# Setup matmuls of an attention block's lead-in, placed behind the gram products of the next step

## The edit

The parts 1, 2 and 3 of TensorE's leftovers (query bound and the key matrix; key bias and one small product; value bias) move from the last slots of step t+2 to step t+3, just behind the gram and value products. Part 0 stays where it was, and so do the VectorE parts. Each entry of the list is (slot in the step, steps of lag, stage).

```diff
                 n, j = divmod(slot, ASLOTS)
                 if 0 <= n < QUADS:
                     scores(n, j)
-                projection(slot, [(3, 2, gram_values), (7, 1, since(1, xln_T)), (8, 3, scaled_T), (10, 6, keys), (10, 2, leftovers)])
+                projection(slot, [(3, 2, gram_values), (7, 1, since(1, xln_T)), (8, 3, scaled_T), (10, 6, keys), (10, 2, lambda t: leftovers(t) if t == 0 else None),
+                                  (4, 3, since(1, leftovers))])
                 k, rest = divmod(slot - WO_AT, 2)
```

## What the kernel has to compute

```python
c = einsum('bhsd,hld->bhsl', xh, Wdkv)                 # xh: layer-normed x by heads
c = (c - c.mean(-1)) * rsqrt(c.var(-1) + 1e-05) * ln_g + ln_b
absorbed = einsum('hij,hlj->hil', Wq, Wuk)
scores = einsum('bhsl,bhtl->bhst', einsum('bhsd,hdl->bhsl', xh, absorbed), c) / sqrt(128)
w = softmax(where(tril, scores, -inf))
oh = einsum('bhst,bhtd->bhsd', w, einsum('bhsl,hld->bhsd', c, Wuv))
out = einsum('bhsd,hed->bhse', oh, Wo_h) -> (b, s, 512) @ Wo.T + bo
```

## Baseline

| | before |
|---|---|
| time, median of 3 (lowest to highest) | 709.21 us (707.59 to 710.42) |
| the profiled execution: its own time, its span | 712.07 us, 710.3 us |
| mean granted TensorE clock | 0.979 of full speed |
| TensorE matmul busy | 657.8 us (93%) |
| VectorE busy | 353.9 us (50%) |
| ScalarE busy | 304.4 us (43%) |
| GpSimd busy | 319.9 us (45%) |
| chain that ended last | TensorE 81%, VectorE 9%, ScalarE 3%, issue 3%, DMA 2% |

### Its profile

How to read it: one execution, slowest core, us unless ns; L and a number is a source line. 1 busy time by engine, 2 the same in 40 slices (tenths; PEclk the granted TensorE clock), 3 DMA queues, 4 the chain that set the end, 5 groups by cost and what they waited for, 6 DMA issues and landing times.

```text
span 710.3 us, 12393 instructions
## 1 busy us (share of the span) xinstructions
PE 657.8 (93%) x4042; PEld 332.6 (47%) x4042; DVE 353.9 (50%) x748; ACT 304.4 (43%) x480; POOL 319.9 (45%) x436
## 2 busy tenths in 40 slices
PE   7676989998999999899998999999999999999995
PEld 6564445555544444443444444444444444444442
DVE  4774767775677888766354562322132221322222
ACT  3443566666565655565244351243203332043311
POOL 5663767776764555564163433233312332133321
PEclk9997999999999999999999999999999999999998
DMA  9434343233233223352023100100001000000001
GB/s 216 105 96 113 93 118 108 78 104 91 76 80 104 91 76 88 109 179 60 16 70 94 30 0 16 45 0 0 0 16 45 0 0 0 30 30 0 0 15 44
DMA packets 55628, 43.20 MB, mean 61 GB/s; under 512 B 31201, under 2 KB 45601, under 8 KB 55585
## 3 DMA queue, kind: packets, MB, share of 16 engines
q1 hardware_dynamic: 51072, 36.19, 18.4%
q0 software_dynamic: 3232, 6.29, 3.1%
q10 hardware_dynamic: 1280, 0.16, 0.2%
HBM read 26.77 MB, written 12.71 MB: 56 GB/s over the span
## 4 chain that ended last, share of the span: by engine, by line
PE 81%; DVE 9%; ACT 3%; issue 3%; DMA 2%; POOL 1%; SPq 0%; ACTq 0%; DVEq 0%; POOLq 0%
PE PS L1301 31%; PE PS L1327 16%; PE PS L1268 10%; PE PS L1280 7%; PE PS L1140 4%; PE PS L1223 3%; DVE rowmax L934 3%; PE PS L1241 2%; PE PS L1292 1%; PE PS L1225 1%; DVE REG_W L861 1%; PE PS L1107 1%; ACT REG_P L676 1%; PE PS L1244 1%; DMA REG_P<-in_L_attn_Wuv 1%
## 5 line engine op out<-in xcount | busy, mean ns | idle before, releaser
L1301 PE MATMUL PS<-OT,REG_W 128*128 (+1 forms) x1024 | 227.5, 381 | 0.0
L1301 PEld LDWEIGHTS PS<-OT,REG_W 128*128 (+1 forms) x1024 | 100.3, 98 | 126.2 <-issue 12.0
L676 ACT ACTIVATE REG_P<-PS,kscale 128x512 f32<-128x512 f32 x160 | 107.0, 689 | 86.7 <-PE PS L1241 52.4
L934 DVE TENSOR_REDUCE rowmax<-PS 128x1 f32<-128x512 f32 (+3 forms) x176 | 108.6, 631 | 66.7 <-PE PS L1225 66.4
L563 POOL TENSOR_TENSOR REG_P<-STK,REG_P 128x512 f32 (+1 forms) x64 | 74.0, 1157 | 129.1 <-ACT REG_P L707 129.1
L1038 DVE SCALAR_TENSOR_TENSOR STK<-PS,sup,STK 128x512 f32<-128x512 f32 x64 | 48.0, 750 | 118.8 <-PE PS L1301 111.2
L519 POOL TENSOR_SCALAR_AFFINE_SELECT REG_P<-REG_P 128x256 f32<-128x256 f32 (+1 forms) x160 | 59.7, 379 | 72.9 <-ACT REG_P L676 72.3
L707 ACT ACTIVATE REG_P<-STK 128x512 f32 (+1 forms) x64 | 40.1, 627 | 92.9 <-DVE STK L1038 92.9
L1223 PE MATMUL PS<-STK 96*128 96x512 f16 (+3 forms) x256 | 65.0, 305 | 9.1 <-DVE rowmax L934 4.4
L1280 PE MATMUL PS<-WoT,OT 128*128 128x512 f32 x128 | 64.8, 600 | 1.0 <-DVE REG_W L877 0.6
L1327 PE MATMUL PS<-STK,REG_P 128*128 128x512 f16 x256 | 57.9, 379 | 0.0
(11 more groups left out here) (154 smaller groups left out, 847.6 us busy)
## 6 DMA issues: line engine op xcount, KB each, us to landing
REG_W<-in_L_attn_x SPq DMA_DIRECT2D x32, 256.0 KB, 2.9
STK<-SX SPq DMA_DIRECT2D x48, 128.0 KB, 3.0
STK<-SK SPq DMA_DIRECT2D x48, 128.0 KB, 3.4
SX<-REG_W SPq DMA_DIRECT2D x16, 256.0 KB, 3.3
SK<-REG_W SPq DMA_DIRECT2D x16, 256.0 KB, 2.4
out_x<-WoT SPq DMA_DIRECT2D x16, 256.0 KB, 2.0
REG_W<-in_L_ffn_w_gate POOLq DMA_DIRECT2D x4, 512.0 KB, 3.4
REG_W<-in_L_ffn_w_up POOLq DMA_DIRECT2D x4, 512.0 KB, 3.5
```

What stands on the lines that cost most here:

```text
L676: act.activation(prob[:, n % 2, k, :], bank(2 + v % 2), ACT.Exp, scale=kscale[:, 2:3])\
L934: dve.tensor_reduce(rowmax[:, n % 2, heads[0]:heads[-1] + 1, s], PS[:, u % 2, 0:len(heads) * w].rearrange("p (i c) -> p i c", c=w), AX.X, ...
L1301: last = pe.matmul(bank(2 * m + u).rearrange("p (s t) -> p s t", t=P), w_gu[:, m, k, bass.ds(i * P, P)], x2T[:, bass.ds(c * GROUPS + k, 1) ...
```

## On the chip

The edit saved 0.83% of the run time.

| | before | after |
|---|---|---|
| time, median of 6 runs each | 709.22 us | 703.38 us |
| profiled execution: its own time, its span | 712.07 us, 710.3 us | 701.88 us, 700.1 us |
| first score product starts (profile) | 60.04 us | 49.52 us |
| from there to the end of the span | 650.3 us | 650.6 us |

The ratio is 0.9917 with a 95% interval of 0.9892 to 0.9942: 4.1 to 7.7 us faster, 5.84 us by the medians. By the two profiles all of it is made before the first score product; what follows takes as long as before.

The account below looks back on a forecast made before the run. VectorE was to limit the lead-in steps, and TensorE to set the pace afterwards. Savings of 3.85 us from three VectorE waits and 0.5 us from a fourth, 4.35 us, took 709.2 to about 704.9 us, range 702.5 to 708.2.

Parts of the forecast that it names:

- VectorE becomes the limit of these steps: Lead-in steps before the first score product: VectorE should find TensorE's moved group done, so its three waits, 3.85 us, go.
- The three waits before the multiplies: Lead-in: VectorE's idle times for gram products before its next multiply, 1.28 + 0.82 + 1.75 = 3.85 us, all to go.
- the fourth: End of the last lead-in step: VectorE's 1.16 us wait before tile 5's low part, of which 0.5 us should go.
- The way from the keys to the scores: First keys through memory to first scores: length unchanged, TensorE's 4.4 us wait for the stack staying, just earlier.
- A lead-in that ends earlier ends the kernel earlier: After the lead-in: TensorE sets the pace, 93% busy, so the kernel should end earlier by the same amount.
- The other side: Lead-in: moved groups get VectorE's results late and hold up the transposes about 2 us; 711.2 us, slower given 0.04.
- the waits of the engine whose order changes: Lead-in: TensorE's waits for VectorE's setup results before the three moved groups, 5.8 us together, taken as the gain's upper bound.

## Review

### Why the prediction was right

The prediction said 704.9 us, 4.35 us faster, because VectorE's waits for the gram products in the lead-in would go; measured were 703.38 against 709.22 us, 5.84 us faster (4.1 to 7.7).

**The main cause.** In the old order TensorE waited, at the end of each of three lead-in steps, for VectorE's setup results, and the next step's gram products stood behind that wait; VectorE then idled until those products came. With the gram products in front VectorE runs through. The stretch from its multiply of tile 1 to the first key product shrank from 23.61 us (the same within 0.01 us in three profiles) to 18.31 us, that is by 5.30 of the 5.84 us, and VectorE's idle time in it from 5.01 us to nothing. Moving one part at a time shows that the order does it: with the first part alone moved the idle time before tile 2's multiply (1.28 us) went, and with the last part alone moved that time stood unchanged, as did tile 3's (0.82 us), while the last two (1.75 and 1.16 us) went.

**VectorE becomes the limit of these steps: right.** With the moved matmuls left out of the old order altogether, the stretch was 17.99 us, 0.3 us below the change, and these 0.3 us are instructions of VectorE that got shorter (1.18 and 0.15 us instead of 1.43 and 0.21). The other reading, that TensorE's own moved work, some 4.6 us, would count too, would have needed about 14 us.

**The sum of the terms: one was too small.** The three waits before the multiplies were put at 3.85 us, and went whole. Of the fourth, the 1.16 us before the low part of tile 5, the prediction took 0.5 us; all of it went. That is 5.01 us. The last 0.3 us lie at the same four places, 0.06 to 0.09 us each: an instruction that need not wait starts a little before the listed end of the one ahead (after the change tile 2's multiply starts at 28.09 us, and the one ahead is listed from 28.00 for 0.15). The savings add step by step: with the last of the three parts moved alone the two earlier waits stood unchanged and the stretch was 20.54 us.

**The waits were not pure order.** The prediction took all of VectorE's waits for a matter of order. Those before tiles 2 and 3 were: the granted clock of 26 to 40 us was 1.00 before and after. In 40 to 46 us it was 0.72 in all three profiles of the kernel before and 1.00 after the change. At 0.72 the last part's products and tile 4's gram and value products took 4.41 us (4.42 and 4.41 in the other two profiles), against 2.79 us at 1.00 with the first part alone moved; the waits at tiles 4 and 5 were 1.75 and 1.16 us, against 0.42 and 0.86. So some 1.6 us of the 5.0 us (1.75 + 1.16 - 0.42 - 0.86) were matmuls at the lower level of 1.2 GHz. The change saved them too: some gram products of tiles 2 to 4 ran at the low level in all four profiles in which the last part stood in its old place, and none in the four in which it was moved or left out. Order alone is thus some 3.4 us of the 5.0; that the rest would go with it was not foreseen, and is luck. A higher clock over the whole execution (0.989 against 0.979 in the two first profiles) is not what the kernel gained by: with the moved matmuls left out it was 0.979 again, and the kernel was 3.8 to 7.1 us faster. The fall in 40 to 46 us came behind a 2.0 us wait of TensorE, but an equally long wait in the same profile (2.06 us, up to 29.03) had none behind it. The Trainium skill, page "TensorE: Matmul & The Clock Gate", Part 1, calls the low level the default, which activity lifts; the rows agree as far as a fall stands behind a wait, and do not show which wait brings one.

**The way from the keys to the scores: as said, but noisy.** The prediction let the 4.4 us wait for the stack stay. It was 1.8 us after, but also 1.7 us in the third profile of the unchanged kernel, where the first store of keys happened to take 2.03 instead of 4.45 us. So it takes no change to bring it, and together with the clock and the start ahead of the stretch it is why the two first profiles lie 10.2 us apart and the medians 5.84. Whether the change makes the long store rarer was not measured.

**A lead-in that ends earlier ends the kernel earlier: right.** From the first score product to the end the kernel took 650.3 us before and 650.6 us after, so nothing of the gain was waited off again.

**The other side did not come.** The moved parts holding up the transposes by 2 us would have given 711.2 us. The last part waited 0.5 us for its input, and the scaled transposes wait 0.9 us for GpSimd, without an effect on VectorE.

**What stays open.** With the parts at the end of the later step, behind the transposes, the stretch was 18.74 us, nearly as short, but the kernel took 707.24 us against 709.85, 2.3 us more than the stretch promises. The profile shows a long store there, and 2.2 us more from the first key product to the first score product than after the change; whether that holds for the median was not measured.

### What to carry to other kernels

When two engines stop for each other once per step, look at what stands in the queue behind a wait: work that is ready should be ahead of work that waits for the partner's last result. Price the gain by the partner's idle time in that stretch (5.01 us here), not by the waits of the engine whose order changes (5.8 us): with the last part alone moved the stretch lost 3.07 us, near VectorE's 2.91 us (1.75 + 1.16) and not TensorE's 2.0 us. Look at the granted clock in the stretch, as some of that idle time can be a slow partner, and check that the rest of the chain keeps its length. Compare two profiles stretch by stretch, and profile the unchanged kernel again before a difference outside the changed stretch is put down to the change: 4.0 us of the 10.2 us here (1.6 ahead of it, 2.4 in the store) came and went in one unchanged program.

### What the runs showed of the hardware

The store of the first keys, 256 KB, took 2.02 to 2.04 us in five profiles and 4.45, 3.86 and 3.82 us in three. In those three, and only there, a fetch of instructions fell inside it. The transfers of one microsecond of the second profile of the unchanged kernel (51 to 52 us, store from 49.96), by queue and kind with packets, MB and share of the 16 transfer engines:

```profile
q1 hardware_dynamic: 103, 0.18, 46.2%
q8 instruction: 1, 0.02, 8.2%
```

And of the third profile (50 to 51 us, ahead of a store from 51.55):

```profile
q8 instruction: 1, 0.02, 6.2%
```

In the long stores most of the 256 KB moved within a microsecond, and the rest came piece by piece with no other queue moving (in the first profile 112 packets in 52 to 53 us, 3 in 54 to 55 and 6 in 55 to 56), so no competing data transfer shows. Eight of eight profiles fit, but no run moved the fetch by itself, so that it delays the store is inferred. The Trainium skill, page "Runtime: NRT & Kernel Launch", section "Instruction fetch mechanics", calls the cost of crossing into the next block of instructions "mostly hidden". For the engine that fetches nothing here speaks against that; the transfer of data beside it took 1.8 to 2.4 us longer than without.

The granted clock of the same program at the same place, 20 to 25 us, was 0.66, 1.00 and 0.70 in three executions, and moved the start of the stretch by 1.6 us (25.25 and 25.31 against 23.70). The page "TensorE: Matmul & The Clock Gate" of the Trainium skill, Part 1, says of the number of matmuls that run before the clock rises that it is "run-variable"; these rows agree that it differs between executions of one kernel.
